# A sandwich layer of attention and gated feed-forward on eight cores: where the first loads come from and when, the spacing of the weight conversions, single tiles of the down weights, and a later scale in the second layer norm

## The chip, the cores and the metric

The kernel runs on the 8 cores of one Trainium2 chip. Each core has its own two of the 16 sequences and computes alone; the cores exchange nothing, but share the memory. The time of a run is the device time in microseconds (us) of the slowest core. Engines are named TensorE (PE in the profile; PEld is its weight load), VectorE (DVE), ScalarE (ACT), GpSimd (POOL) and SyncE (SP). Each engine works through its own queue in order, and an instruction at the head of a queue that waits for a semaphore holds up all behind it. DMA transfers are issued by SP, ACT and POOL from the same queues as their other instructions.

## The reference

For each of 16 sequences of 2048 rows by 1024, in float32 (the layer norms have no scale or shift):

```python
def _L0_attn_ref(x, Mq, Mk, Mv):            # B, C = 16, 2048; H = 8 heads, K = 64, V = 128
    q = (x @ Mq).reshape(B, H, C, K)
    k = (x @ Mk).reshape(B, H, C, K)
    v = (x @ Mv).reshape(B, H, C, V)
    scores = jnp.einsum('bhqk,bhck->bhqc', q, k).reshape(B * H, C, C)
    att = jax.nn.softmax(scores / jnp.sqrt(jnp.float32(K)), axis=1)
    att4 = att.reshape(B, C, H, C)
    out = jnp.einsum('bqhc,bhcd->bqhd', att4, v)
    return out.reshape(B, C, H * V)
def _L0_ffn_ref(x, w_gate, w_up, w_down):   # weights int32, times 1/127
    gate = jnp.einsum('bsd,hd->bsh', x, wg)
    up = jnp.einsum('bsd,hd->bsh', x, wu)
    h = jax.nn.silu(gate) * up
    return jnp.einsum('bsh,dh->bsd', h, wd)
x = x + _layernorm(_L0_attn_ref(_layernorm(x), Mq, Mk, Mv))
x = x + _layernorm(_L0_ffn_ref(_layernorm(x), w_gate, w_up, w_down))
```

The reshapes don't transpose, so a "head" is a block of 256 rows, and the softmax runs over the queries of a block. That makes the attention 16 independent groups a core, of 256 rows each, and the feed-forward can begin on a block of 512 rows when two groups are done.

## The kernel before

**Tiles and stages.** A core's 4096 rows are 32 tiles of 128 rows (T, n) and 8 blocks of 512 (blk, n). Three stages overlap on TensorE. The *projections* take a block of the normed and transposed input (`xnT`) and make queries and keys (`qk_unit`, into the staging tiles `qst` and `kst`) and values (`v_unit`, into `vst`), which are stored to memory (`qk_d`, `v_d`). The *attention* walks 256 steps K, 16 to a group G: `s_unit` makes scores with four matmuls into S, ScalarE takes the exponential (line 490) with the sums, VectorE scales the value tile by their reciprocals (`v_scale`, lines 500 and 501), and `av_unit` multiplies both into O (eight matmuls for each half c). The *feed-forward* takes blocks of 512 rows: for each of 24 hidden tiles (ht) a gate unit and an up unit of eight matmuls (F from `x2T` and `wgu`), with tanh on ScalarE (line 610) and two products on VectorE (lines 614 and 637, the latter into `hT`), then 16 parts of down units (F from `wd_sb` and `hT`). The first blocks of projections run alone; from block 4 on attention units are woven in; then the feed-forward runs with the remaining attention beside it.

**Order.** One Python pass emits everything into the engines' queues. `P.now` is a planned time; each unit of TensorE advances it (`P.tick`, `P.spent`, 0.216 us for a matmul of 512 columns), `P.later(d, f)` emits f at the first tick that is at least d later, and `run_side` weaves in attention units. So a planned time decides only the order in the queues; the chip runs each queue as its waits allow. All matmuls that go through `P.mm` show line 71, all DMAs that go through `P.dma` line 75, the transposing ones line 78.

**Around the change.** `load_x` (line 265) loads an input tile into one of four buffers `xl`, tiles 0 to 7 from SP's queue, later ones from ScalarE's; tile T + 4 is loaded when tile T has been normed (`ln1`, line 270), and waits for the first half of the key weights. The attention's residual needs the same input again: `load_x1` (line 461) loads it into `x1`, the first four tiles from ScalarE's queue, in `s_unit` at t = 12. `load_qk` (line 445) brings a group's queries and keys (512 KB, and two quarters of 128 KB for the other partition half) from `qk_d`, `load_v` (line 456) a value tile half (128 KB), both from SP's queue; group 0's loads and the first twelve value halves are issued after the projections of blocks 0 to 3 (line 826), group 1's in `s_unit`. The gate and up weights come as integers; `convert` (line 782) lets GpSimd's queue rewrite one hidden tile of them as bfloat16 in memory (`gu_bf`), behind a wait for the TensorE unit that the tables `early_conv` and `later_conv` (lines 813, 814) name; `load_wgu` fetches them for each block, four deep. The down weights are loaded once into `wd_sb` by `load_wd` (line 858), two hidden tiles a DMA, at twelve points of the first block, from GpSimd's queue, each behind a wait for the unit just written.

**The second layer norm.** When a group's output is complete, `half_stats` (line 548) takes its statistics for each half of 128 rows (d), `ln2` (line 555) lets GpSimd make the reciprocal deviation and the shift, and then, by planned delays, `scale` runs on ScalarE (line 564, two instructions), `residual` on VectorE 1.3 later (line 571, two), `stats3` for the next layer norm 4.0 later, and `flip` 4.0 after that, which norms the tile and transposes it into `x2T` by a DMA from SP:

```python
        def scale():
            t = [P.act(lambda e, part=part: e.activation(
                part, part, AF.Identity, bias=nbB[:, s:s + 1], scale=rsB[:, s:s + 1]), shift)
                for part in halves]
            P.later(1.3, lambda: residual(t))
        ...
        P.later(2.2, scale)
```

Of the kernel before, what the change touches and what calls it, by code (L numbers as in the profile page):

```python
# [17 lines left out]
NHT = 24  # L18
EPS = 1e-5
# [101 lines left out]
def build():  # L121
    nc = bass.Bass("TRN2", target_bir_lowering=False, dynamic_dma_scratch_size=16384)
    x_hbm = nc.dram_tensor("x", [NB, 2048, D], F32, kind="ExternalInput").ap()
# [24 lines left out]
    q_x1a = [P.sem(f"q_x1a{i}") for i in range(4)]  # L148
# [113 lines left out]

    xl_tok, xl_free, xn_tok, xn_read, xnT_tok, tp_free, proj_done = {}, {}, {}, {}, {}, {}, {}

    def load_x(T, *waits):
        xl_tok[T] = P.dma("sync" if T < 8 else "scalar", xl[T % 4][:, :],
                          x_hbm[T // 16, 128 * (T % 16):128 * (T % 16 + 1), :],
                          q_xl[T % 4], *waits)

    def ln1(T):  # L270

        s = T % 4
        ready = ln_stats(xl[s], bnA, mvA, vfA, rsA, s, EPS, xl_tok[T])
        busy = xn_read[T - 4] if T >= 4 else None
        ready = ln_shift(mvA, rsA, nbA, s, ready)

        def finish():
            t = xl_free[T] = xn_tok[T] = ln_scale(xn[s], xl[s], rsA, nbA, s, ready, busy)
            if T + 4 < 32:
                load_x(T + 4, t, w_tok["k0"])  # L280

        P.later(2.2, finish)
# [159 lines left out]
    s_done, x1_tok, x1_out, y2_tok = {}, {}, {}, {}  # L442
# [18 lines left out]
    def load_x1(n):  # L461
        x1_tok[n] = P.dma("scalar" if n < 4 else "sync", x1[n % 8][:, :],
                          x_hbm[n // 16, 128 * (n % 16):128 * (n % 16 + 1), :],
                          q_x1a[n] if n < 4 else q_x1[n % 8],
                          x1_out[n - 8] if n >= 8 else None, *(ramp_idle if 4 <= n < 8 else ()))

    def s_unit(K):
        G, t = K // 16, K % 16
        s_at[0] = P.now
        if t == 0 and G + 1 < 16:  # L470
            load_qk(G + 1)
# [83 lines left out]
    def ln2(G, d, stats):  # L555
# [30 lines left out]
        P.later(2.2, scale)  # L586
# [182 lines left out]
    load_w("k1", 2, wk, mk_hbm, 512, (4, 4), (0, 512))  # L769
    P.tick(1.75)  # L770
# [42 lines left out]
    early_conv = {22 + 5 * c: c for c in range(8)}  # L813
    later_conv = {(4 + u // 16, u % 16): 8 + c for c, u in enumerate(4 + 7 * c // 2 for c in range(16))}
    for u, unit in enumerate(first + rest, 16):
        if u in turn_at:
            turn(turn_at[u])
        if u in norm_at:
            ln1(norm_at[u])
        unit()  # L820
        if u in early_conv:
            convert(early_conv[u], ("c_tensor", P.count["c_tensor"]))
        P.tick(4 * MM)
    o_free += [bank_free["O0"], bank_free["O1"]]
    s_first += [tp_free[18], tp_free[19]]
    load_qk(0)
    for K in range(6):
        for c in range(2):
            load_v(K, c)
# [28 lines left out]
    def load_wd(c, *waits):  # L858
        src = bass.AP(wd_hbm.tensor, 2 * c * 131072, [[1024, 128], [131072, 2], [1, 1024]])
        dst = bass.AP(wd, 2 * c * 1024, [[NHT * 1024, 128], [1024, 2], [1, 1024]])  # L860
        wd_tok[:] = [P.dma("gpsimd", dst, src, q_wd, *ramp_idle, *waits)]

    first_block = {}
    for c in range(12):
        first_block[6 + 4 * c // 3] = lambda *w, c=c: load_wd(c, *w)
# [9 lines left out]
    for n in range(NBLK):  # L875
        for ht in range(NHT):
            for unit in (gate_unit, up_unit):
                unit(n, ht)
                P.spent(4 * MM, 0.5)
            if n == 0 and ht in first_block:  # L880
                first_block[ht](("c_tensor", P.count["c_tensor"]))
        for j in range(4):
            for part in range(4):
                down_unit(n, j, part)
                P.spent(6 * MM, 0.5)
# [36 lines left out]
```

How the kernel before makes its waits and increments, by code:

```python
                def body(eng, ops=self.ops[name]):  # L105
                    seen = {}
                    for waits, fn, inc, amt in ops:
                        for s, v in waits:
                            if seen.get(s, 0) < v:
                                seen[s] = v
                                eng.wait_ge(self.h[s], v)
                        if fn is None:
                            continue
                        made = fn(eng)
                        if inc is not None:
                            made.then_inc(self.h[inc], amt)
```

## Time and profile before

| | |
|---|---|
| time, median of 3 runs | 1738.67 us (1735.37 to 1741.79) |
| the profiled execution | 1740.38 us |
| its span on the slowest core (7) | 1738.8 us |
| spans of the eight cores | 1727.4 to 1738.8 us |
| mean granted clock of core 7 | 0.992 |
| TensorE busy | 1656.8 us (95%) |
| VectorE, ScalarE, GpSimd busy | 945.8 (54%), 816.1 (47%), 144.6 (8%) |

The page and the rows below are of one profiled execution, on core 7 where nothing else is said. Times are from the start of that core's span. A busy TensorE is not one at its peak, and the granted clock (PEclk) is a share of full speed: 1.00 is 2.4 GHz, and a stretch with less was in part at the lower level of 1.2 GHz. "Idle before" is the time that the engine stood before an instruction, with the one whose end released it. "DMA" is the mean busy share of the 16 DMA engines, which can come out above 1.

### The profile page before, as it was taken

How to read it: one execution, taken by the hardware profiler on the slowest of the kernel's cores; microseconds unless marked ns; L12 is line 12 of the kernel's file. 1: busy time of each engine (PE TensorE's matmuls, PEld its weight loads, DVE VectorE, ACT ScalarE, POOL GpSimd, SP SyncE). 2: the span in 40 equal slices, each digit the busy share in tenths (PEclk: the TensorE clock that was granted, in tenths of full speed). 3: DMA queues.
4: the chain of work that ended last, by engine and by line, in shares of the span. 5: the costliest groups of instructions: out<-in, count | busy, mean ns of one | idle time of the engine just before them, and what ended most of it. 6: DMA issues, size and time to landing. Idle time of an engine off the chain costs nothing.

```text
span 1738.8 us, 32304 instructions; the slowest of 8 cores (1727.4 to 1738.8 us)
## 1 busy us (share of the span) xinstructions
PE 1656.8 (95%) x11072; PEld 798.8 (46%) x11072; DVE 945.8 (54%) x2131; ACT 816.1 (47%) x985; POOL 144.6 (8%) x271
## 2 busy tenths in 40 slices
PE   5998998999899999999999999999999999999998
PEld 3543444444344444444444444444444444444443
DVE  4433565647355655556565656564656565755433
ACT  3543665655344544555455545554455454542111
POOL 2111111101000000100010001000100010001000
PEclk9999999999899999999999999999999999999999
DMA  8898897879945664466436553755266625651531
GB/s 190 195 213 210 186 216 154 196 217 208 216 141 147 186 184 127 114 202 169 142 104 212 161 161 91 215 159 177 87 203 161 189 86 173 160 159 49 158 97 49
DMA packets 205375, 281.04 MB, mean 162 GB/s; under 512 B 48416, under 2 KB 126240, under 8 KB 205216
## 3 DMA queue, kind: packets, MB, share of 16 engines
q1 hardware_dynamic: 178704, 228.65, 46.1%
q0 software_dynamic: 13968, 23.07, 9.3%
q10 hardware_dynamic: 12544, 27.27, 5.3%
q8 instruction: 92, 1.51, 0.3%
q14 instruction: 67, 0.55, 0.1%
HBM read 260.05 MB, written 46.14 MB: 176 GB/s over the span
## 4 chain that ended last, share of the span: by engine, by line
PE 78%; DVE 8%; issue 4%; ACT 4%; DMA 3%; SPq 1%; POOL 1%; DVEq 0%; ACTq 0%; POOLq 0%
PE F L71 57%; PE O L71 14%; PE S L71 7%; DMA wgu<-gu_bf 2%; ACT E L490 1%; DVE y L531 1%; DVE x L571 1%; DVE bnB L551 1%; ACT y L564 1%; DVE hT L637 1%; DMA wq<-mq 1%; DVE th L614 1%; DVE vt L501 1%; SPq L78 1%; DMA qk<-qk_d 1%
## 5 line engine op out<-in xcount | busy, mean ns | idle before, releaser
L71 PE MATMUL F<-x2T,wgu 128*128 128x512 bf16 x3072 | 764.7, 380 | 22.9 <-DVE hT L637 9.9
L490 ACT ACTIVATE E<-S 128x2048 bf16<-128x2048 f32 x256 | 480.6, 1877 | 555.8 <-PE S L71 555.4
L71 PEld LDWEIGHTS F<-x2T,wgu 128*128 128x128 bf16 x3072 | 260.2, 97 | 367.1 <-issue 165.4
L71 PE MATMUL F<-wd_sb,hT 128*128 128x512 bf16 x1536 | 357.4, 379 | 0.0
L71 PEld LDWEIGHTS O<-vt,E 128*128 128x128 bf16 x4096 | 270.3, 98 | 133.9 <-issue 20.1
L614 DVE SCALAR_TENSOR_TENSOR th<-th,F 128x512 f32<-128x512 f32 x192 | 132.0, 688 | 360.8 <-ACT th L610 360.7
L71 PE MATMUL O<-vt,E 128*128 128x128 bf16 x4096 | 312.0, 219 | 10.5 <-DVE vt L501 5.6
L71 PEld LDWEIGHTS F<-wd_sb,hT 128*128 128x128 bf16 x1536 | 141.6, 98 | 167.9 <-issue 23.3
L501 DVE TENSOR_SCALAR vt<-vt,rsx 128x512 bf16<-128x512 bf16 x512 | 166.4, 349 | 47.8 <-DVE rsx L500 47.8
L71 PE MATMUL S<-qk 64*128 64x512 bf16 x1024 | 156.8, 385 | 13.0 <-ACT E L490 10.1
L531 DVE TENSOR_TENSOR y<-y,O 128x512 f32<-128x512 f32 x192 | 122.9, 681 | 65.9 <-PE O L71 65.9
L610 ACT ACTIVATE th<-F 128x512 f32<-128x512 f32 x192 | 113.7, 592 | 77.9 <-PE F L71 69.9
L637 DVE TENSOR_TENSOR hT<-th,F 128x512 bf16<-128x512 f32 x192 | 131.0, 682 | 20.9 <-PE F L71 20.4
L71 PE MATMUL F<-wv,xnT 128*128 128x512 bf16 x384 | 93.3, 379 | 4.2 <-ACT kst L319 3.4
L71 PEld LDWEIGHTS S<-qk 64*128 64x128 bf16 x1024 | 29.4, 94 | 123.4 <-issue 123.4
L242 POOL TENSOR_TENSOR rsB<-vfB,mhalf 128x1 f32<-128x1 f32 x64 | 43.2, 675 | 484.2 <-DVE vfB L240 448.9
L677 POOL TENSOR_TENSOR rsC<-vfC,mhalf 128x1 f32<-128x1 f32 x31 | 20.3, 654 | 716.8 <-DVE vfC L675 661.0
L564 ACT ACTIVATE y<-y,nbB,rsB 128x512 f32<-128x512 f32 x64 | 48.7, 808 | 55.5 <-POOL nbB L252 55.2
L260 DVE TENSOR_TENSOR x<-x,y 128x1024 f32<-128x1024 f32 x31 | 37.9, 1223 | 46.2 <-ACT y L256 46.2
L672 DVE BATCH_NORM_STATS2 bnC<-y 128x6 f32<-128x512 f32 x62 | 42.8, 691 | 36.1 <-ACT y L665 34.3
L256 ACT ACTIVATE y<-y,nbC,rsC 128x1024 f32<-128x1024 f32 x31 | 38.4, 1238 | 43.8 <-POOL nbC L252 43.8
L71 PE MATMUL F<-xnT,wk 128*128 128x512 bf16 (+1 forms) x208 | 52.1, 387 | 4.3 <-DVE kst L318 3.4
(76 smaller groups left out, 903.1 us busy)
## 6 DMA issues: line engine op xcount, KB each, us to landing
wgu<-gu_bf SPq DMA_DIRECT2D x192, 512.0 KB, 4.6
vt<-v_d SPq DMA_DIRECT2D x512, 128.0 KB, 2.9
out<-x SPq DMA_DIRECT2D x31, 512.0 KB, 3.2
x<-x SPq DMA_DIRECT2D x28, 512.0 KB, 5.6
xl<-x ACTq DMA_DIRECT2D x24, 512.0 KB, 9.4
gu_bf<-gu POOLq DMA_DIRECT2D x24, 512.0 KB, 9.6
qk<-qk_d SPq DMA_DIRECT2D x16, 512.0 KB, 5.4
wd_sb<-wd POOLq DMA_DIRECT2D x12, 512.0 KB, 10.7
```

The lines of the kernel that those rows point to most:

```text
L71: "tensor", lambda t: t.matmul(out, lhsT, rhs, start=start, stop=stop),
L242: return P.pool(lambda g: g.tensor_tensor(rs[:, s:s + 1], vf[:, s:s + 1], mhalf[:, 0:1], AL.pow), t, const_done)
L256: return P.act(lambda a: a.activation(dst[:, :], y[:, :], AF.Identity, bias=nb[:, s:s + 1], scale=rs[:, s:s + 1]), *waits)
L260: return P.dve(lambda v: v.tensor_tensor(xt[:, :], xt[:, :], y[:, :], AL.add), *waits)
L490: lambda s: s.activation(to, S[:, :], AF.Exp, scale=0.125, accum_out=accx[:, K % 16:K % 16 + 1]),
L501: vs_tok[K, c] = P.dve(lambda v: v.tensor_scalar(v_[:, :], v_[:, :], r, None, AL.mult), rs_tok[K], v_tok[K, c])
L531: t = P.dve(lambda v, d=d, part=part: v.tensor_tensor(part, part, O[d][:, :], AL.add), done, y2_tok[u, d])
L564: t = [P.act(lambda e, part=part: e.activation(part, part, AF.Identity, bias=nbB[:, s:s + 1], scale=rsB[:, s:s + 1]), shift) for part in h ...
L610: tanh = P.act(lambda s: s.activation(t_[:, :], F[0][:, :], AF.Tanh, scale=1.0 / 254.0), done, th_read[i - 1] if i else None, *(() if i el ...
L614: bank_free["F0"] = gated[i] = P.dve(lambda v: v.scalar_tensor_tensor(t_[:, :], t_[:, :], 1.0, F[0][:, :], AL.add, AL.mult), tanh)
L637: lambda v: v.tensor_tensor(dst, t_[:, :], F[1][:, :], AL.mult), done, gated[i],
L672: b = P.dve(lambda v: v.bn_stats(bnC[:, o:o + 6], y[:, lo:lo + 512]), t)
```

## The change

- The first four input tiles are loaded into `x1` itself, where the residual finds them; `load_x1` does nothing for them. Tiles 4 to 7 are loaded right after the second half of the key weights has been issued, still behind the wait for the first half; the loads behind `ln1` begin with tile 8 and lose that wait.
- `load_qk(0)` and `load_qk(1)` are written after unit 50 of the first projections, and the first six value tiles' halves c = 0 after units 54, 56 and 58; only the halves c = 1 stay behind the projections.
- The eight early conversions are written after units 22, 25, 29, 32, 36, 39, 43 and 46, before after 22, 27, 32, ... 57; the sixteen later ones start four units later and come every 3.3 units, before every 3.5.
- In `ln2` the delay ahead of `scale` is 3.4, before 2.2.
- The down weights are loaded by 24 DMAs of one hidden tile each, spread over the gate and up units 3 to 41 of the first block, before by 12 of two tiles after the up units of hidden tiles 6, 7, 8, 10, ... 20.

```diff
--- before.py
+++ after.py
@@ -145,7 +145,6 @@
     q_w = [P.sem(f"q_w{i}") for i in range(5)]
     q_qks = [P.sem(f"q_qks{i}") for i in range(NBLK)]
     q_vs = [P.sem(f"q_vs{i}") for i in range(4)]
-    q_x1a = [P.sem(f"q_x1a{i}") for i in range(4)]
     q_qk = [P.sem(f"q_qk{i}") for i in range(2)]
     q_v = [P.sem(f"q_v{i}") for i in range(12)]
     q_x1 = [P.sem(f"q_x1{i}") for i in range(8)]
@@ -260,24 +259,29 @@
         return P.dve(lambda v: v.tensor_tensor(xt[:, :], xt[:, :], y[:, :], AL.add), *waits)
 
 
+    x1_tok = {}
     xl_tok, xl_free, xn_tok, xn_read, xnT_tok, tp_free, proj_done = {}, {}, {}, {}, {}, {}, {}
 
     def load_x(T, *waits):
-        xl_tok[T] = P.dma("sync" if T < 8 else "scalar", xl[T % 4][:, :],
-                          x_hbm[T // 16, 128 * (T % 16):128 * (T % 16 + 1), :],
-                          q_xl[T % 4], *waits)
+
+        dst, q = (x1[T], q_x1[T]) if T < 4 else (xl[T % 4], q_xl[T % 4])
+        xl_tok[T] = P.dma("sync" if T < 8 else "scalar", dst[:, :],
+                          x_hbm[T // 16, 128 * (T % 16):128 * (T % 16 + 1), :], q, *waits)
+        if T < 4:
+            x1_tok[T] = xl_tok[T]
 
     def ln1(T):
 
         s = T % 4
-        ready = ln_stats(xl[s], bnA, mvA, vfA, rsA, s, EPS, xl_tok[T])
+        src = x1[T] if T < 4 else xl[s]
+        ready = ln_stats(src, bnA, mvA, vfA, rsA, s, EPS, xl_tok[T])
         busy = xn_read[T - 4] if T >= 4 else None
         ready = ln_shift(mvA, rsA, nbA, s, ready)
 
         def finish():
-            t = xl_free[T] = xn_tok[T] = ln_scale(xn[s], xl[s], rsA, nbA, s, ready, busy)
-            if T + 4 < 32:
-                load_x(T + 4, t, w_tok["k0"])
+            t = xl_free[T] = xn_tok[T] = ln_scale(xn[s], src, rsA, nbA, s, ready, busy)
+            if 8 <= T + 4 < 32:
+                load_x(T + 4, t)
 
         P.later(2.2, finish)
 
@@ -439,7 +443,7 @@
 
 
     qk_tok, v_tok, exp_tok, rs_tok, vs_tok, av_tok = {}, {}, {}, {}, {}, {}
-    s_done, x1_tok, x1_out, y2_tok = {}, {}, {}, {}
+    s_done, x1_out, y2_tok = {}, {}, {}
     x2T_tok, s_at, o_free = {}, [0.0], []
 
     def load_qk(G):
@@ -459,15 +463,16 @@
                             v_stored[2 * b + c, t % 2], av_tok[K - 6, c] if K >= 6 else None)
 
     def load_x1(n):
-        x1_tok[n] = P.dma("scalar" if n < 4 else "sync", x1[n % 8][:, :],
-                          x_hbm[n // 16, 128 * (n % 16):128 * (n % 16 + 1), :],
-                          q_x1a[n] if n < 4 else q_x1[n % 8],
+        if n < 4:
+            return
+        x1_tok[n] = P.dma("sync", x1[n % 8][:, :],
+                          x_hbm[n // 16, 128 * (n % 16):128 * (n % 16 + 1), :], q_x1[n % 8],
                           x1_out[n - 8] if n >= 8 else None, *(ramp_idle if 4 <= n < 8 else ()))
 
     def s_unit(K):
         G, t = K // 16, K % 16
         s_at[0] = P.now
-        if t == 0 and G + 1 < 16:
+        if t == 0 and 1 < G + 1 < 16:
             load_qk(G + 1)
         if t == 12:
             load_x1(2 * G)
@@ -583,7 +588,7 @@
             x2T_tok[n] = P.flip(dst, x2[d][:, :], q_x2T[4 * (blk % 2) + jj], t,
                                 *([up_done[blk - 2]] if blk >= 2 else ramp_idle if blk else ()))
 
-        P.later(2.2, scale)
+        P.later(3.4, scale)
 
     up_done = {}
 
@@ -767,6 +772,8 @@
     P.tick(1.75)
     ln1(1)
     load_w("k1", 2, wk, mk_hbm, 512, (4, 4), (0, 512))
+    for T in range(4, 8):
+        load_x(T, w_tok["k0"])
     P.tick(1.75)
     w_ready = [[w_tok["q"]], [w_tok["k0"], w_tok["k1"]]]
     ln1(2)
@@ -810,23 +817,27 @@
     norm_at = {17: 8, 18: 9, 19: 10, 20: 11,
                25: 12, 26: 13, 27: 14, 28: 15, 34: 16, 36: 17, 38: 18, 40: 19}
     turn_at = {24: 8, 25: 9, 26: 10, 27: 11, 33: 12, 34: 13, 35: 14, 36: 15, 49: 16, 51: 17, 53: 18, 55: 19}
-    early_conv = {22 + 5 * c: c for c in range(8)}
-    later_conv = {(4 + u // 16, u % 16): 8 + c for c, u in enumerate(4 + 7 * c // 2 for c in range(16))}
+    early_conv = {22 + 7 * c // 2: c for c in range(8)}
+    later_conv = {(4 + u // 16, u % 16): 8 + c for c, u in enumerate(8 + 10 * c // 3 for c in range(16))}
     for u, unit in enumerate(first + rest, 16):
         if u in turn_at:
             turn(turn_at[u])
         if u in norm_at:
             ln1(norm_at[u])
         unit()
+        if u == 50:
+            load_qk(0)
+            load_qk(1)
+        if u in (54, 56, 58):
+            for K in (u - 54, u - 53):
+                load_v(K, 0)
         if u in early_conv:
             convert(early_conv[u], ("c_tensor", P.count["c_tensor"]))
         P.tick(4 * MM)
     o_free += [bank_free["O0"], bank_free["O1"]]
     s_first += [tp_free[18], tp_free[19]]
-    load_qk(0)
     for K in range(6):
-        for c in range(2):
-            load_v(K, c)
+        load_v(K, 1)
 
 
     main = [0.0]
@@ -856,13 +867,8 @@
     ramp_idle = [proj_done[7], qk_stored[6], qk_stored[7], *(v_stored[p, h] for p in (2, 3) for h in range(2))]
 
     def load_wd(c, *waits):
-        src = bass.AP(wd_hbm.tensor, 2 * c * 131072, [[1024, 128], [131072, 2], [1, 1024]])
-        dst = bass.AP(wd, 2 * c * 1024, [[NHT * 1024, 128], [1024, 2], [1, 1024]])
-        wd_tok[:] = [P.dma("gpsimd", dst, src, q_wd, *ramp_idle, *waits)]
-
-    first_block = {}
-    for c in range(12):
-        first_block[6 + 4 * c // 3] = lambda *w, c=c: load_wd(c, *w)
+        wd_tok[:] = [P.dma("gpsimd", wd[:, 1024 * c:1024 * (c + 1)], wd_hbm[c, :, :], q_wd,
+                           *ramp_idle, *waits)]
 
     UNITS = 2 * NHT + 16
     main = [0.0]
@@ -877,8 +883,10 @@
             for unit in (gate_unit, up_unit):
                 unit(n, ht)
                 P.spent(4 * MM, 0.5)
-            if n == 0 and ht in first_block:
-                first_block[ht](("c_tensor", P.count["c_tensor"]))
+                if n == 0 and 3 <= 2 * ht + (unit is up_unit) <= 41:
+                    at = 2 * ht + (unit is up_unit) - 3
+                    for c in range(24 * at // 39, 24 * (at + 1) // 39):
+                        load_wd(c, ("c_tensor", P.count["c_tensor"]))
         for j in range(4):
             for part in range(4):
                 down_unit(n, j, part)
```

## Rows read from the trace of the kernel before

**Rows 1.** The page's first line: span and cores.

```profile
span 1738.8 us, 32304 instructions; the slowest of 8 cores (1727.4 to 1738.8 us)
```

**Rows 2.** Busy us (x instructions) of each engine in stretches, then PEclk, DMA share, GB/s.

```profile
80.00:110.00 30.00, 30.00 (x165) 14.53 (x163) 12.44 (x28) 16.08 (x19) 6.73 (x15) 1.00 1.00 199
150.00:170.00 20.00, 14.42 (x68) 5.51 (x68) 5.45 (x12) 9.98 (x11) 2.90 (x6) 0.83 0.97 227
355.00:385.00 30.00, 30.00 (x217) 14.33 (x215) 15.52 (x36) 14.40 (x19) 0.00 (x0) 1.00 0.62 187
430.00:470.00 40.00, 31.31 (x200) 13.69 (x199) 14.89 (x35) 13.45 (x16) 3.57 (x5) 0.87 1.03 205
```

**Rows 3.** Waits of PE, 500 to 1510: us in total, times, longest us.

```profile
PE S L71 <- ACT E L490: 10.1, 6, 1.7
PE F L71 <- DVE hT L637: 8.6, 6, 1.7
```

**Rows 4.** Waits of PE, 140 to 500.

```profile
PE F L71 <- DMA wgu<-gu_bf: 9.7, 3, 4.8
PE O L71 <- DVE vt L501: 5.6, 5, 2.0
...
PE F L71 <- ACT kst L319: 3.4, 2, 2.2
PE S L71 <- DMA qk<-qk_d: 2.9, 1, 2.9
...
PE F L71 <- DVE hT L637: 1.4, 1, 1.4
```

**Rows 5.** Instructions in order of time, 689 to 698: start, us, what [idle before].

```profile
689.13 0.61 PE L71 MATMUL S<-qk 64*128 64x512 bf16 x4
...
694.10 1.52 ACT L564 ACTIVATE y<-y,nbB,rsB 128x512 f32<-128x512 f32 x2 [5.07 <-POOL nbB L252]
...
697.62 0.61 PE L71 MATMUL S<-qk 64*128 64x512 bf16 x4 [1.71 <-ACT E L490]
```

**Rows 6.** The same, 783 to 789.

```profile
783.89 1.33 DVE L571 TENSOR_TENSOR x<-x,y 128x512 f32<-128x512 f32 x2
...
785.74 0.68 DVE L234 BATCH_NORM_STATS2 bnB<-x 128x6 f32<-128x512 f32 x1
...
787.54 0.69 DVE L637 TENSOR_TENSOR hT<-th,F 128x512 bf16<-128x512 f32 x1
...
788.38 1.02 PE L71 MATMUL F<-x2T,wgu 128*128 128x512 bf16 x4 [1.36 <-DVE hT L637]
```

**Rows 7.** The same: block 1's last transposed input, and its first gate matmul.

```profile
526.08 1.22 SPq L78 DMA_TRANSPOSE x2T<-x  x1
...
544.17 1.03 PE L71 MATMUL F<-x2T,wgu 128*128 128x512 bf16 x4
```

**Rows 8.** SP's queue in order of time, 0 to 145: start, us, what.

```profile
1.06 25.04 SPq L75 DMA_DIRECT2D xl<-x  x8
141.59 3.83 SPq L75 DMA_DIRECT2D v_d<-vst  x2
```

**Rows 9.** ScalarE in order of time, near 38: the store of block 0's keys.

```profile
38.45 0.38 ACTq L75 DMA_DIRECT2D qk_d<-kst  x1
```

**Rows 10.** DMA issues of the whole span: count, KB each, median us to landing.

```profile
qk_d<-kst ACTq DMA_DIRECT2D x8, 512.0 KB, 9.3
...
wv<-mv POOLq DMA_DIRECT2D x2, 1024.0 KB, 19.4
...
wq<-mq POOLq DMA_DIRECT2D x1, 1024.0 KB, 13.5
```

**Rows 11.** TensorE on core 3 in order of time, near 64.

```profile
63.95 1.89 PE L71 MATMUL O<-wv,xnT 128*128 128x512 bf16 x8 [1.74 <-DMA wv<-mv]
```

**Rows 12.** ScalarE on core 0 in order of time, near 102.

```profile
102.25 3.37 ACTq L75 DMA_DIRECT2D xl<-x  x1
```

**Rows 13.** Chain of waits that ended last, near 436: start, us, what.

```profile
436.00 14.23 DMA wgu<-gu_bf
```

## The prediction

> **What bounds the kernel now.** I read the span first, then the busy time by stretches, then who waited for whom on TensorE, then the instructions in order of time around the longest kinds of stop. The slowest core, 7, spans 1738.8 us [rows 1]; the profiled execution took 1740.4, 1.6 more, and the median of the three runs is 1738.7. I make the sum against 1740.4 and take the 1.7 off at the end. TensorE is the bound: it hardly rests except at stops of one to five microseconds, so what the change is worth is the stops that it removes, less those that it makes, plus what the clock gives back around them.
>
> The stops lie in three places. From 500 to 1510 us there are two kinds, six of each: 10.1 us in which a score matmul waits for the exponential before it, and 8.6 in which a gate matmul waits for the product into hT [rows 3]. Between 140 and 500 they are mixed: 9.7 us for gate and up weights in three stops, 2.9 for the first queries and keys, 5.6 for scaled values, 3.4 for the key evacuation on ScalarE, 1.4 for hT [rows 4]. And the granted clock falls to its lower level for a part of some stretches: 0.83 over 150 to 170 is (1 - 0.83) x 20 = 3.4 us lost, 0.87 over 430 to 470 is 5.2 [rows 2].
>
> **The scale of the second layer norm, 1.2 us later in the plan (line 588).** One line of the diff, and I expect the most of it. The kernel's queues are written in the order of planned times. In the down stage the scale of a query block's second half is due 2.2 us after its statistics, which the plan's steps of 1.3 (six matmuls) round to 2.6: the same step as the next score unit, but just ahead of it, so ScalarE takes it first. The price: the scores are on PE at 689.13, but ScalarE sits 5.07 us waiting for GpSimd's shift, then runs the two scales, then the exponential, and the next score matmul stands 1.71 [rows 5]. With 3.4 instead of 2.2 the due time falls behind that step, the exponential goes first, and the scale waits where nobody needs ScalarE. All six stops of this kind have this form: 6 x 1.7 = -10.1, bounds -10.1 and -5 (half of them, should the scale then stand before the copy of O).
>
> In the gate and up stage the scale keeps its place on ScalarE, but what follows it on VectorE moves. Now the residual of the second half (1.33) and the next statistics (two of 0.68 and two small ones, 1.7) lie ahead of the product into hT, which is late and makes PE wait 1.36 [rows 6]. After the change these 3.06 us come behind that product and ahead of the next one. A hidden tile takes about 5.0 us (217 matmuls in 30 us, 36 to a tile), and VectorE is busy 15.5 of 30 there, 2.6 of 5.0 [rows 2], so the next tile has 2.4 free for 3.06. About 0.3 should stay of each stop: 6 x 1.1 = -6.6. Bounds: -8.6 if all fits, and +5 if the group stands in front of the next product with nothing done ahead.
>
> The same two effects occur once each before 500: the 2.0 stop for scaled values near 335, where the residual stands in front of them on VectorE, -1.8 (the longest of the five in that row), and the 1.4 for hT, -1.1 [rows 4]. Together -2.9, bounds 0 and -3.4. The transposed input of block 1 is issued 18 us ahead of its first use [rows 7], and the later blocks repeat it; only before the last block is the lead short (some 5 us with the landing), and there the plan's rounding gives the delay back or adds one step of 1.3: nothing, bounds 0 and 1.3.
>
> **Queries, keys and half the values ahead.** They leave the place where they hurt: the 2.9 stop at 155 goes [rows 4], and of the 3.4 of clock there I take half, 1.7, since the stop for the key evacuation of 2.2 just behind it stays: -4.6, bounds -2.9 and -6.3. But the loads don't run where they are written. SP's queue has nothing between the input loads that end at 26 us and the value stores at 142 [rows 8], and their only wait is for block 0's stores: the keys' store is issued at 38.45 [rows 9] and such stores land 9.3 later [rows 10]. So they start at 48 us, not at the PE unit 50 behind which they are written, since nothing makes SP wait for that unit. Two of 512 KB with their four quarters of 128 KB, 1.5 MB in all, then run into the value weights, for which TensorE is already waiting on some cores (1.74 on core 3) [rows 11]. The price: the query weights, 1024 KB with the queue almost to themselves, landed in 13.5 us; the value weights, same size, with ScalarE's transfers beside them, in 19.4 [rows 10], 1.44 times. One more queue beside them at the same ratio adds 5.9 if it is there throughout; it is there for most of it, so I take +4.7, and +1.7 for the clock after such a stop: +6.4. Bounds: 0 if the rings have room, +10 if the second weight half waits for all of it and the clock loses 3.4.
>
> The Trainium skill (DMA: Bandwidth & Descriptors, Queues, rings and completion order) says that each engine takes turns packet by packet between the queues that have work. By that rule the early loads take a third of the turns from the value weights at once, which speaks against this part; if instead the queue written first were served first, the part would cost nothing and the sum would be 6.4 lower. The ratio 19.4 to 13.5 agrees with turns.
>
> The values' first six loads wait for block 1's stores and run near 100 us, 0.8 MB, beside the conversions.
>
> **First conversions closer.** Eight are issued at 22, 25, 29, ... 46 instead of every fifth unit to 57, so about two more fall before 110 us, where the DMA engines are already at 1.00 [rows 2]. When the queues are full ScalarE's own issue instructions block it: 3.37 us for one input tile on core 0 [rows 12], behind which evacuations wait. I take +1.5, bounds -1 (the stretch behind becomes emptier) and +6 (two such blocks that reach PE, 2 x 3). GpSimd's later work behind the waits is the input layer norm, whose tiles are needed eight units later: nothing.
>
> **Input tiles kept.** Four ScalarE loads of 512 KB go, whose issues hide beside the attention's exponentials, and would cost PE nothing without that, as no score waits there; the loads of tiles 4 to 7 still wait for the first key weights, as now. Nothing, whichever way.
>
> **Down weights by single tiles.** 24 issues instead of 12, from hidden tile 1 instead of 6 to tile 20 as now. The engines stand at 1.03 while they run and at 0.62 in the 30 us before [rows 2]; gate and up weights then take 14.2 us to land [rows 13], and PE waits 9.7 in three stops, with 5.2 of clock: 14.9. Starting five tiles earlier puts a quarter of the bytes into the emptier stretch, but the end stays crowded: I take half, -7.5, bounds 0 and -14.9. GpSimd now waits at twice as many places for a PE unit of 2.5 us; the layer norm's small operations queue behind that, and the lead of the transposes, 18 us [rows 7], covers it. Without that cover each would cost up to 2.5.
>
> **The sum.** -10.1 - 6.6 - 2.9 - 4.6 + 6.4 + 1.5 - 7.5 = -23.8. 1740.4 - 23.8 = 1716.6, and 1.7 less for the median: 1714.9, I say 1715.
>
> **Rivals.** (a) The rings have room and the down weights free their whole price: wv 0, conversions 0, 14.9 instead of 7.5, all of hT, all clock at 155: -10.1 - 8.6 - 2.9 - 6.3 - 14.9 = -42.8, 1696. For it: the smoothing is right in kind. Against it: TensorE meets the value weights without slack today.
> (b) The first 140 us take it back, and the early loads don't do what they are written for: +10 at the value weights, +6 at the conversions, and no gain at the down weights: -10.1 - 6.6 - 2.9 - 4.6 + 16 = -8.2, 1730.5. For it: 1.00 of the engines and the 1.74 stop. This is also what the rule of turns, named above, makes most of.
> (c) Slower: on VectorE the two halves' groups fall together in front of one product into hT, or of a scaled value. Then 6.1 us of extra work meet 2.4 free, each of the 14 places (12 and the two before 500) stops for 3.2 to 3.7 instead of 1.6: +23 to +30 in place of -19.6. With the rest at -4.2: 1757 to 1764. It decides against the kernel when the mean stop passes 2.5 us (14 x 2.5 = 35 against 21 now and 4 gained elsewhere, with half a per cent beyond). Against it: the two halves stay one tile apart in the plan.
>
> **How the numbers follow.** Forecast 0.60, (a) 0.12, (b) 0.22, (c) 0.06. The likeliest gives 1715. With the bounds above, mostly independent, the forecast's own range is about 1701 to 1730; (b) reaches to 1733; so 1701 to 1733 leaves out (c) and most of (a). Half a per cent, 8.7 us, is about what a measurement here can tell from no change: below 1730 is faster. That holds for nearly all of the forecast, (a), and about half of (b): 0.81. Same: 0.13. Slower: 0.06.
>
> **What would show it.** Right: between 500 and 1510 the row for the score matmul's wait for the exponential is gone and that for hT below 2.5 us; no stop for queries and keys at 155; SP issuing them near 48 us, and value weights landing in 22 to 26 us with a PE stop of 2 to 6 near 56 to 65; gate and up weights' wait at 3 to 6. Wrong: steady stops that have only moved; a stop for the value weights under 1 us; PE waiting on ScalarE's evacuations between 85 and 115 for more than 5; a down stage that waits for its weights.

## The result, and the profile after

The kernel after takes 1728.91 us in the median of five runs. Ratios and intervals, here and below, leave out executions in which the cores of a die ran slower at a lower granted clock. Against the kernel before, run on the same chip (1740.54), the ratio is 0.993 with a 95% interval of 0.9914 to 0.9946: 12 us, seven tenths of a per cent, faster. The forecast was 1715; the direction is right and the time lies in the range, but only about half of the forecast gain of 24 is there. The slowest core is 7, as before:

```profile
span 1727.1 us, 32336 instructions; the slowest of 8 cores (1708.9 to 1727.1 us)
```

The waits of TensorE come first, in the same stretches as in [rows 3, 4], on core 7 (us in total, times, longest us). From 500 to 1500:

```profile
PE F L71 <- DVE th L619: 2.3, 7, 0.5
PE F L71 <- DVE rsx L505: 0.4, 2, 0.2
```

Both kinds of stop of [rows 3], 18.7 us together, are gone; 2.7 is left, most of it at `th`, the other of the two products on VectorE. From 140 to 500:

```profile
PE F L71 <- DMA x2T<-x: 2.3, 1, 2.3
...
PE F L71 <- DMA wgu<-gu_bf: 0.9, 1, 0.9
```

Against [rows 4], the gate and up weights fell from 9.7 to 0.9, the wait for queries and keys is gone, and a new one has come, for the transposed input `x2T`. The stretch ahead of these was not worth a group of rows before: from 20 to 140 its longest stop in the kernel before is 1.9.

```profile
PE O L71 <- ACT xnT L305: 3.2, 2, 1.9
```

In the kernel after:

```profile
PE O L71 <- DMA wv<-mv: 11.8, 1, 11.8
PE O L71 <- ACT qst L323: 6.6, 2, 6.4
```

TensorE stands 11.8 us for the value weights and 6.4 for one evacuation of queries. The clock follows. Stretches of core 7, as in [rows 2] (busy us and instructions of each engine, PEclk, DMA share, GB/s):

First two of the kernel before:

```profile
60.00:80.00 20.00, 20.00 (x118) 10.07 (x117) 14.11 (x33) 13.73 (x15) 6.27 (x15) 1.00 0.69 176
110.00:140.00 30.00, 30.00 (x164) 14.58 (x163) 6.02 (x9) 8.75 (x12) 1.64 (x3) 1.00 0.91 194
```

Then the kernel after:

```profile
60.00:80.00 20.00, 8.23 (x29) 3.12 (x27) 5.44 (x13) 5.82 (x6) 2.76 (x8) 0.66 0.76 205
...
110.00:140.00 30.00, 23.61 (x98) 9.91 (x96) 7.26 (x14) 8.54 (x11) 4.11 (x8) 0.89 1.02 218
150.00:170.00 20.00, 20.00 (x100) 9.36 (x99) 5.01 (x9) 4.72 (x8) 0.49 (x1) 1.00 0.26 91
355.00:385.00 30.00, 27.69 (x198) 13.17 (x196) 14.52 (x36) 15.08 (x19) 1.34 (x3) 0.94 0.82 208
430.00:470.00 40.00, 37.51 (x262) 17.46 (x259) 24.72 (x56) 19.60 (x25) 5.84 (x12) 1.00 1.05 204
```

Where [rows 2] had 0.83 and 0.87, at 150 and 430, it is now 1.00; but 60 to 80 has 0.66, 110 to 140 has 0.89 and 355 to 385 has 0.94, all three 1.00 before: a part of each was at the lower level of 1.2 GHz. Not all of that is lost, since TensorE stood for a part of it. What is lost shows in the matmuls, in order of time (start, us, what, idle before):

```profile
60.08 1.89 PE L71 MATMUL O<-wv,xnT 128*128 128x512 bf16 x8
73.74 3.57 PE L71 MATMUL O<-wv,xnT 128*128 128x512 bf16 x8 [11.77 <-DMA wv<-mv]
77.10 3.19 PE L71 MATMUL F<-wv,xnT 128*128 128x512 bf16 x11
...
120.72 3.57 PE L71 MATMUL O<-xnT,wk 128*128 128x512 bf16 x8 [6.39 <-ACT qst L323]
124.08 2.94 PE L71 MATMUL O<-wv,xnT 128*128 128x512 bf16 x8
```

Eight matmuls take 1.89 at full speed and 3.57 behind either stop. Behind the first, 1.7 is lost in the eight and 0.6 in the eleven (11 x 1.89 / 8 = 2.6): 2.3. Behind the second, 1.7 and 1.0: 2.7.

**Milestones.** Which stretch won and which lost can be read from one instruction that occurs equally often in all kernels: ScalarE's exponential E<-S, one for each of the 256 steps. On core 7 the first one of the kernel before, and then that of the kernel after, in order of time (start, us, what, idle before):

```profile
158.94 1.88 ACT L490 ACTIVATE E<-S 128x2048 bf16<-128x2048 f32 x1 [3.33 <-PE S L71]
```

```profile
180.36 1.88 ACT L495 ACTIVATE E<-S 128x2048 bf16<-128x2048 f32 x1 [0.51 <-ACT xn L255]
```

After 180 us of work the new kernel is 21.4 us behind. The start of the first, the 65th and the last exponential, worked out in this way as means over the eight cores of each profiled execution:

| | first | 65th | last | first to 65th | 65th to last |
|---|---|---|---|---|---|
| before | 157.2 | 478.1 | 1545.7 | 320.9 | 1067.6 |
| after | 172.4 | 482.1 | 1532.4 | 309.7 | 1050.3 |
| later scale alone (e1) | 156.9 | 473.1 | 1523.7 | 316.2 | 1050.6 |
| early loads alone (e11) | 165.2 | 484.8 | 1551.7 | 319.6 | 1066.9 |
| after, scale as before (e3) | 171.8 | 486.0 | 1553.8 | 314.2 | 1067.8 |
| after, loads behind the value weights (e2) | 164.2 | 473.6 | 1523.8 | 309.4 | 1050.2 |
| after, conversions as before (e4) | 168.4 | 479.1 | 1529.2 | 310.7 | 1050.1 |
| after, down weights as before (e5) | 173.2 | 486.6 | 1537.0 | 313.4 | 1050.4 |
| after, earlier flip (e6) | 172.3 | 478.7 | 1528.8 | 306.4 | 1050.1 |
| after, e2, e4 and the flip (e7) | 155.1 | 461.3 | 1511.5 | 306.2 | 1050.2 |
| e7, conversions close again (e8) | 164.5 | 470.7 | 1520.9 | 306.2 | 1050.2 |
| e7, down weights as before (e9) | 155.8 | 467.5 | 1518.2 | 311.7 | 1050.7 |
| e7, loads as before (e10) | 156.4 | 465.3 | 1515.4 | 308.9 | 1050.1 |

The change loses 15.2 us ahead of the first exponential, wins 11.2 from there to the 65th, and 17.3 from there to the last. The forecast had +3.3 (6.4 + 1.5 - 4.6), -10.4 (2.9 and 7.5) and -16.7 for these three. The first stretch is wrong by 12 us, on core 7 by 18, and that is the whole of the miss. The other two came out near what was told, the middle one partly by luck: it holds a loss of 3.4 us at `x2T` that the forecast had at nothing (e6 below), and gains that are larger than forecast.

### The profile page after: what moved, and what is told of

The parts are those of the page before. It is cut to its first block, busy times and chain, and to the rows that moved or that the text cites. A ratio compares the mean times of both kernels' runs of the same rounds, so it can differ in the third digit from the quotient of the medians.

```text
span 1727.1 us, 32336 instructions; the slowest of 8 cores (1708.9 to 1727.1 us)
## 1 busy us (share of the span) xinstructions
PE 1655.6 (96%) x11072; PEld 797.4 (46%) x11072; DVE 944.6 (55%) x2131; ACT 815.9 (47%) x985; POOL 145.5 (8%) x283
## 4 chain that ended last, share of the span: by engine, by line
PE 83%; DVE 6%; DMA 3%; issue 3%; ACT 2%; ACTq 1%; SPq 0%; DVEq 0%; POOL 0%; POOLq 0%
PE F L71 61%; PE O L71 14%; PE S L71 7%; DMA wv<-mv 2%; ACTq L75 1%; DVE x L576 1%; DVE th L619 1%; DMA wgu<-gu_bf 1%; ACT E L495 1%; DVE vt L506 1%; DVE y L536 1%; DVE hT L642 1%; DMA x<-x 1%; ACT th L615 0%; DVE bnB L556 0%
## 5 line engine op out<-in xcount | busy, mean ns | idle before, releaser
L71 PEld LDWEIGHTS O<-vt,E 128*128 128x128 bf16 x4096 | 269.6, 98 | 131.5 <-issue 17.2
L642 DVE TENSOR_TENSOR hT<-th,F 128x512 bf16<-128x512 f32 x192 | 131.0, 682 | 21.2 <-PE F L71 21.1
L241 POOL TENSOR_TENSOR rsB<-vfB,mhalf 128x1 f32<-128x1 f32 x64 | 38.8, 607 | 450.6 <-DVE vfB L239 408.4
L71 PEld LDWEIGHTS F<-wv,xnT 128*128 128x128 bf16 x384 | 35.0, 99 | 43.5 <-issue 12.6
```

What stands on the lines that cost most here:

```text
L71: "tensor", lambda t: t.matmul(out, lhsT, rhs, start=start, stop=stop),
L241: return P.pool(lambda g: g.tensor_tensor(rs[:, s:s + 1], vf[:, s:s + 1], mhalf[:, 0:1], AL.pow), t, const_done)
L642: lambda v: v.tensor_tensor(dst, t_[:, :], F[1][:, :], AL.mult), done, gated[i],
```

## The experiments

The theory after the comparison: the later scale is worth more than the whole gain, and the loads brought forward and the closer conversions give back half of it before 140 us, by a late second half of the value weights and by ScalarE blocked in its own DMA issues. The first rival: the late value weights need the closer conversions or the input tiles 4 to 7 too, and the loads alone cost little. The second: the later scale is worth no more than the 12 that came out. Each ratio below is to the kernel before on the same chip, with its 95% interval of some 0.002 to 0.003 either way; times in us worked out from ratios are ratio x 1740, and a difference between two of them is good to some 4 or 5 us. The runs were made on three chips, so they are compared by their ratios. The milestones say where.

**The later scale.** Alone in the kernel before:

```diff
-        P.later(2.2, scale)
+        P.later(3.4, scale)
```

> The kernel before with one line changed: the delay ahead of the second layer norm's scale is 3.4 instead of 2.2. Theory A (the later scale alone takes the two steady kinds of stop away, 10.1 + 8.6 us between 500 and 1510, and leaves small stops of about 2.5 in their place): the two rows fall to under 3 us together, the stop for scaled values near 335 goes, and about 15 to 16 us are gained, less 2 to 5 if the first block's transposed input now lands after its use as in the changed kernel: 1725 to 1728. Rival B (the steady stops went because the loads of the ramp moved everything): the rows keep 10.1 and 8.6, time within 3 us of before. Rival C (the stop for the transposed input at 366 of the changed kernel comes from the early loads, not from the later scale): no such stop here, and 1722 to 1725.

Measured: 1715.72, ratio 0.9865 (0.9845 to 0.9885), -23.5 us, some 10 more than I had expected; this one line is faster than the whole change. And the change without it:

```diff
-        P.later(3.4, scale)
+        P.later(2.2, scale)
```

> The changed kernel with the delay ahead of the scale put back to 2.2. Theory A (the later scale is worth 15 us and costs 2 to 5 at the first block's transposed input): the rows of waits between 500 and 1510 are again 10.1 and 8.6, the stop at 366 is gone, the time is 12 to 16 above the changed kernel, 1741 to 1745, so without it the change would be no gain or a loss. Rival B (the ramp's changes took the steady stops away): 1726 to 1731. Rival C (the stop at 366 is not the scale's): it stays, and the time is 1744 to 1748.

Measured: 1749.82, ratio 1.0067 (1.0051 to 1.0083): the rest of the change makes the kernel slower, by a little more than I had expected. Both waits of [rows 3] are back, 500 to 1500:

```profile
PE S L71 <- ACT E L495: 10.2, 6, 1.7
PE F L71 <- DVE hT L642: 7.1, 5, 1.6
```

In the table e1 wins 17.0 from the 65th exponential on, and e3 loses all of that. From 140 to 500, e1's slowest core shows what else the later scale does:

```profile
PE F L71 <- DMA wgu<-gu_bf: 3.2, 1, 3.2
...
PE S L71 <- DMA qk<-qk_d: 2.7, 1, 2.7
PE F L71 <- DMA x2T<-x: 2.6, 1, 2.6
```

The wait for `x2T` is there without any other part of the change (2.3 to 2.9 on all eight cores) and on no core of e3, so the later scale makes it. The wait for gate and up weights is smaller already, with a mean over the cores of 4.6 against 6.6 in the kernel before. The second rival falls.

**Early loads.** In the kernel after, made to wait for the second half of the value weights:

```diff
-    def load_qk(G):
+    def load_qk(G, *more):
...
-        buf, ready = qk[G % 2], [qk_stored[G // 2], s_done.get(16 * (G - 2) + 15)]
+        buf, ready = qk[G % 2], [qk_stored[G // 2], s_done.get(16 * (G - 2) + 15), *more]
...
-            load_qk(0)
-            load_qk(1)
+            load_qk(0, w_tok["v1"])
+            load_qk(1, w_tok["v1"])
```

> The changed kernel, with the first two groups' queries and keys waiting for the landing of the second half of the value weights. Theory A (their 1.5 MB take the turns of the value weights): the stop of 11.8 us at 62 falls to under 2, the lower clock behind it goes (6.9 us), and the time is 15 to 20 us below the changed kernel, 1709 to 1714; the stop for the query evacuation near 114 falls with it if it was a consequence of the delay. Rival B (the value weights are late for another reason, such as the input tiles 4 to 7 written ahead): stop and time as in the changed kernel, 1727 to 1730. Rival C (the loads only move their damage to the input tiles behind): the stop at 62 goes, but PE waits 8 us or more between 85 and 125, and the gain is under 8.

Measured: 1714.77, ratio 0.9866 (0.9851 to 0.9881), 11 us better than after and less than the 15 to 20 that I had expected. SP's queue on core 7, after and then e2 (start, us, what):

```profile
48.10 4.19 SPq L75 DMA_DIRECT2D qk<-qk_d  x6
```

```profile
62.00 3.56 SPq L75 DMA_DIRECT2D qk<-qk_d  x6
```

The second half of the value weights, in the chain of waits that ended last, after, and then the issues of DMAs in after and in e2 (count, KB each, median us to landing):

```profile
42.51 31.09 DMA wv<-mv
```

```profile
wv<-mv POOLq DMA_DIRECT2D x2, 1024.0 KB, 25.3
```

```profile
wv<-mv POOLq DMA_DIRECT2D x2, 1024.0 KB, 20.2
```

With the queries and keys 14 us later, the value weights land in 20.2, near the 19.4 of [rows 10], and on e2's slowest core TensorE waits 1.1 for them. What is left from 20 to 140 there:

```profile
PE tp L301 <- ACT xnT L309: 5.4, 1, 5.4
PE O L71 <- ACT xnT L309: 2.5, 2, 1.2
PE O L71 <- DMA wv<-mv: 1.1, 1, 1.1
```

The 5.4 is ScalarE again, standing in an issue, this time of a value store (7.43 us).

The 1.5 MB are less than what moved in the longer time. From the issue of the second half to its landing, on core 7, before and then after (columns as above):

```profile
42.57:62.20 19.63, 18.36 (x147) 13.42 (x146) 7.31 (x18) 6.45 (x12) 1.77 (x3) 1.00 1.03 233
```

```profile
42.51:73.60 31.09, 18.19 (x141) 12.73 (x138) 10.88 (x25) 10.97 (x15) 4.20 (x9) 0.86 1.04 253
```

At these rates 4.6 and 7.9 MB moved, 3.3 more. ScalarE issues four input tiles, 2 MB, from 62 to 69 in both kernels: before, the value weights have landed by then; after, the tiles run beside them. So the late half probably meets the next loads too. No run moved those tiles, so that share is not shown by itself.

The early loads alone, in the kernel before:

```diff
+        if u == 50:
+            load_qk(0)
+            load_qk(1)
+        if u in (54, 56, 58):
+            for K in (u - 54, u - 53):
+                load_v(K, 0)
```

(what stood behind the projections and in `s_unit` for these loads is taken out, as in the change)

> This is the kernel before with one part of the change: queries, keys and the first value halves written into the projections, with no added wait. My theory: by themselves they make a stop of 8 to 14 us for the second half of the value weights and cost the clock behind it, 10 to 18 us in all, less the 3 to 5 gained at 155: 1746 to 1756, ratio 1.004 to 1.010. Rival: the harm needs the closer conversions or the input tiles 4 to 7 issued together; alone the loads cost what the prediction said, and the ratio is 0.998 to 1.003 with a stop of 2 to 6 us.

Measured: 1749.17, ratio 1.0047 (1.003 to 1.0065), +8.2 us. The stop for the value weights is 4.4 to 14.1 by core, 11.9 on the slowest:

```profile
PE O L71 <- DMA wv<-mv: 11.9, 1, 11.9
```

So the stop needs neither the closer conversions nor the input tiles, and the first rival falls. On three cores (7.5, 5.7 and 4.4) it was below the 8 that I had named.

**Conversions.** In the kernel after, spaced as before:

```diff
-    early_conv = {22 + 7 * c // 2: c for c in range(8)}
+    early_conv = {22 + 5 * c: c for c in range(8)}
```

> The changed kernel with the early conversions at every fifth unit again (22 to 57). Theory A (the closer conversions fill the queues, so that ScalarE's issue of an input tile blocks for 10 us near 110 and PE waits 6.4 at 114, with 3.4 of clock): the stop at 114 falls to under 2 and the time is 6 to 10 below the changed kernel, 1719 to 1723. Rival B (the block is what the late value weights leave behind, whatever the spacing): the stop at 114 stays at 4 or more and the time is within 3 of the changed kernel. The stop of 11.8 at 62 stays by both.

Measured: 1719.27, ratio 0.9898 (0.9876 to 0.992), 5.6 us better than after, with the two intervals just touching. ScalarE on core 7, after, in order of time (idle before in brackets):

```profile
109.75 10.14 ACTq L75 DMA_DIRECT2D xl<-x  x1
119.98 0.59 ACT L323 CAST qst<-O 128x512 bf16<-128x512 f32 x1 [10.31 <-issue]
```

The issue of one input tile holds ScalarE for 10.14 us, and the evacuation that stands behind it is what TensorE waited 6.4 for. In after the longest such issue is 9.8 to 12.0 on four cores; in e4 it is at most 4.5 on any, and on its slowest core the stop for `qst` is gone, while that for the value weights stays (13.2 on the slowest core). So the stop at 114 is the conversions', and the one at 62 is not. A DMA share near 1 doesn't make such an issue by itself: from 80 to 110 the kernel before has 1.00 [rows 2], and its longest issue on ScalarE before 140, on any core, is 4.9. What in the queues sets the length is not shown here.

**All of the ramp.** The wait at `x2T`, near 366 in after, has its cause on SP's queue:

```profile
361.83 0.38 SPq L75 DMA_DIRECT2D v_d<-vst  x1
362.30 2.16 SPq L78 DMA_TRANSPOSE x2T<-x  x1
```

```profile
368.36 1.73 PE L71 MATMUL F<-x2T,wgu 128*128 128x512 bf16 x4 [2.31 <-DMA x2T<-x]
```

The last transpose of block 0 now stands behind a store of values. In the kernel before it went ahead of the store, 7.1 us before its first reader:

```profile
344.51 1.24 SPq L78 DMA_TRANSPOSE x2T<-x  x1
346.58 0.38 SPq L75 DMA_DIRECT2D v_d<-vst  x1
```

```profile
351.60 1.02 PE L71 MATMUL F<-x2T,wgu 128*128 128x512 bf16 x4 [0.80 <-ACT vst L319]
```

In after, VectorE had the tile normed at 360.2, and the transpose was issued 2.1 later, when the store that waited for its own data had gone:

```profile
359.39 0.81 DVE L245 TENSOR_SCALAR x<-x,mvB,rsB 128x1024 bf16<-128x1024 f32 x1
```

For block 0 alone the `flip` was moved back:

```diff
-            P.later(4.0, lambda: flip(ready))
+            P.later(2.8 if G == 1 else 4.0, lambda: flip(ready))
```

> The changed kernel with the delay ahead of the transposing step 2.8 instead of 4.0 for group 1 alone, so that the second transpose of the first block stands ahead of the 1 MB value store on SP's queue again. Theory A (the stop of 2.3 to 6.7 us for the transposed input at the first block's start is made by that place behind the store): the stop falls to under 1 on all cores, the transpose is issued 2 us earlier or more, and with the clock behind it 3 to 7 us are gained: 1722 to 1726. Rival B (the chain of the layer norm itself ends later and the place on SP doesn't matter): the stop stays at 2 or more, 1726 to 1730.

Measured: 1724.50, ratio 0.99 (0.9879 to 0.992), 5 us better than after, the intervals just touching. On core 7 the same two stand the other way round, and the wait for `x2T` is at most 1.9 on any core (mean 0.9), 5.2 in after (mean 3.2). I had expected less than 1 on all. Most of the difference is in the landing: behind the store the transpose took 5.5 to 8.8 us to land, ahead of it 4.4 to 6.1. In the table e6 wins 3.4 from the first to the 65th exponential and nothing else.

```profile
351.98 1.23 SPq L78 DMA_TRANSPOSE x2T<-x  x1
353.47 0.44 SPq L75 DMA_DIRECT2D v_d<-vst  x1
```

The edit also brings the norming on VectorE forward, by the same 1.2 of planned time.

The edits of e2, e4 and e6 together:

> The changed kernel with three repairs: queries and keys wait for the value weights, early conversions at every fifth unit as before, the transpose ahead of the value store. Theory A (three separate prices): the first repair alone gave 14 us, the second 10, the third should give 4: 1699 to 1703, no stop over 2.5 us between 20 and 500. Rival B (the first two share their price, since the crowded queues behind the late value weights are what the conversions meet): 1704 to 1710. Rival C (queries and keys at 62 now delay the input tiles): a stop of 3 or more between 80 and 125.

Measured: 1703.82, ratio 0.9789 (0.9768 to 0.9811), 37 us faster than before and 25 faster than after: the best of all, better than both kernels. Its slowest core from 20 to 140:

```profile
PE O L71 <- ACT xnT L309: 2.6, 2, 1.4
PE O L71 <- DMA wv<-mv: 1.5, 1, 1.5
PE tp L301 <- ACT xnT L309: 1.3, 1, 1.3
PE O L71 <- ACT qst L323: 0.2, 1, 0.2
```

No stop there is longer than 1.5, and the first exponential comes at 155.1, ahead of the kernel before and 17.3 ahead of after: more than e2's 8.2 and e4's 4.0 together, so while one of the two causes stays, a part of what the other cost stays too. The time falls between what I had expected for separate prices and for a shared one; the next run decides. The same with the conversions close again (the edits of e2 and e6 alone):

> As the run with three repairs, but with the conversions as close as in the changed kernel. Theory A (the closer conversions have a price of their own, by ScalarE's blocked issue near 90 of 4 to 7 us and the clock behind it): 6 to 9 us above the run with three repairs, with PE waiting 4 or more for ScalarE's copy near 91. Rival B (they only hurt behind late value weights): within 2.5 us of it, no such wait.

Measured: 1712.35, ratio 0.9828 (0.9802 to 0.9855), 6.8 us behind e7 by the ratios and 9.4 at the first exponential, where all of it lies. On its slowest core ScalarE stands 9.65 us in one issue, and TensorE from 20 to 140:

```profile
PE O L71 <- ACT qst L323: 6.1, 2, 5.9
PE O L71 <- DVE vst L322: 4.0, 1, 4.0
```

**Down weights.** Loaded as before (12 DMAs of two tiles), in the kernel after and in e7; the edit is the diff's part on `load_wd` taken back:

```diff
-                if n == 0 and 3 <= 2 * ht + (unit is up_unit) <= 41:
...
+            if n == 0 and ht in first_block:
+                first_block[ht](("c_tensor", P.count["c_tensor"]))
```

> The changed kernel with the down weights loaded as before, by 12 transfers of two tiles from hidden tile 6. Theory A (the spread over more of the first block, by single tiles, is worth about half of the 14.9 us lost there): PE's wait for gate and up weights is back at 6 to 10 us with some lower clock behind, and the time is 5 to 10 above the changed kernel, 1734 to 1739. Rival B (the first block was relieved by other parts, such as conversions that end earlier or the later scale): the wait stays under 3 and the time is within 3 of the changed kernel, 1727 to 1732.

Measured: 1731.99, ratio 0.9951 (0.9933 to 0.9969). That is 3.7 us behind after, with intervals that overlap: by itself inconclusive. The table has the same 3.7 from the first to the 65th exponential, as a mean over the cores.

> This is e7_qk_conv_flip with the down weights loaded as in the kernel before (12 DMAs of two tiles). My theory: single tiles take away waits for gate and up weights of 3 to 6 us on every core and some clock behind them, so without them the time is 5 to 10 us above e7's 1704 (ratio to before 0.982 to 0.985), and TensorE shows those waits again between 410 and 470. Rival: the 3 us that undoing it in the changed kernel cost is all that it is worth: ratio 0.979 to 0.981.

Measured: 1712.01, ratio 0.984 (0.9817 to 0.9863), 8.9 behind e7, and here the intervals don't touch; the table puts 5.5 of it from the first to the 65th exponential. On its core 6 the waits are back (1.4 to 7.6 by core, none in e7):

```profile
PE F L71 <- DMA wgu<-gu_bf: 7.6, 3, 3.3
```

**Early loading, once it waits.** e7 with the loads behind the projections:

> This is e7_qk_conv_flip with the first queries, keys and values loaded behind the projections, as in the kernel before. My theory: loading them ahead of the end of the projections, once it waits for the value weights, is worth the one stop of 2.9 us near 155 and half the clock beside it, so the time is 2 to 5 us above e7's 1704 (ratio 0.980 to 0.982) and the stop is there again. Rival: moved ahead they still cost as much as they save in the crowded stretch before 140; then the ratio is e7's or below, 0.979 or less, and the stop at 155 is bought with stops before 140 that are absent here.

Measured: 1707.65, ratio 0.9813 (0.979 to 0.9837), 4 us behind e7, but the intervals overlap. The stop for queries and keys is on all eight cores again (0.3 to 2.5; core 7 below), and none is there in e7, so the sign is likely right and the size is not settled; the table puts the same 4.0 ahead of the 65th exponential.

```profile
PE S L71 <- DMA qk<-qk_d: 2.5, 1, 2.5
```

## Why the prediction was right in part, and where it failed

**Right: the second layer norm.** The two scale places were told as they came: in after the exponential goes first and the scale behind it, near 692:

```profile
692.75 1.88 ACT L495 ACTIVATE E<-S 128x2048 bf16<-128x2048 f32 x1 [1.25 <-PE S L71]
694.67 1.52 ACT L569 ACTIVATE y<-y,nbB,rsB 128x512 f32<-128x512 f32 x2
```

The price of six places (16.7) stands against 17.0 in e1 and 17.3 in after. The 0.3 that I let stay at each group on VectorE is there too, at the other product: `hT` has no stop left, and `th` has seven of 0.2 to 0.5 (2.3 together, 0.5 before). Rival (c), the groups falling together on VectorE, didn't occur. Between the first and the 65th exponential e1 wins 4.7 where I had 2.9, the new stop for `x2T` taken off already.

**Right: the wait at 155, and the waits for gate and up weights.** Both are gone. For the down weights I took half of 14.9, of which 5.2 was clock. The waits went nearly to nothing, as at the optimistic end, and the time that this is worth is 8.9 by the ratio and 5.5 by the table in e7, where nothing else is late, and 3.7 in after. So 7.5 was a fair size for a wrong reason: the 5.2 counted the lower level also while TensorE stood; the matmuls there were only some 3.6 longer than at full speed. In e9 the waits have a mean of 4.2 over the cores, and the stretch between the first and the 65th exponential is 5.5 longer than in e7, which leaves 1.3 for the clock.

**Wrong: the value weights, +6.4 with bounds 0 and +10.** The mechanism, the place (SP issuing at 48) and the sign were as told, the landing of 25.3 in the median lies in the 22 to 26 named, and still the term was too small. The step that failed is the one from the median to the wait. I took one addition, 5.9, for both halves of the value weights. (I called it the same ratio, but it is the same difference: 1.44 times 19.4 would have added 8.5.) What ended the wait was the second half alone, written last, and it bore all the delay. Over the cores the first half took 16.4 to 19.8 us before and 16.1 to 21.1 after; the second took 17.2 to 21.1 before and 25.1 to 33.3 after. On core 7 that is 31.1 against 19.6, 11.5 more, and the stop is 11.8. The other possibility that I named, that the loads cost nothing, falls with e11. The clock is the smaller part: 2.3 behind the stop, where I had 1.7 with 3.4 as the worst. Together 14.1 on core 7, beyond the bound. Alone the early loads cost 8.2 net by e11, while I had +1.8 (6.4 less the 4.6 at 155).

**Wrong: the conversions, +1.5 with bounds -1 and +6.** I named ScalarE's own issues as the danger, and priced one by the 3.37 of [rows 12]. The kernel before has longer ones already, 4.89 on the same core 0. With the conversions closer the same kind of instruction took 10.14 on core 7, and 6.4 of it reached TensorE, with 2.7 of clock behind. Undoing it gains 5.6 in after and 6.8 in e7's setting (4.0 and 9.4 at the first exponential): about the upper bound. Both prices were taken in proportion from rows of a stretch that still went through, although the DMA engines stood at 1.00 there already [rows 2].

On core 7 these add up: 11.8 + 2.3 + 6.4 + 2.7 is 23.2, less the 2.9 of stop that went at 155 it is 20.3; the first exponential is 21.4 late. It is rival (b)'s ramp, dearer than I made it, with the forecast's gains behind. One of the signs that I had named for a wrong forecast is there too, TensorE waiting on ScalarE's evacuations for more than 5, near 114.

**Wrong: the transposed input, 0.** I looked at the lead in block 1, where it is 18 us [rows 7], and in the last block, but not in block 0, where it was some 7 and a store of values stood next in the queue. The later scale moved the last transpose behind that store: 2.3 to 5.2 of stop on seven cores, worth 5 us by e6's ratio and 3.4 by the table. That the moved step's queue must be looked at in each block, the first above all, is what I left out.

By the runs the change is -23.5 (scale, the `x2T` stop within it), +8.2 (loads), +5.6 (conversions) and -3.7 (down weights): -13.4, and the measured ratio says -12.2. Two of these prices are taken in the kernel before and two in the one after, and each is good to 4 or 5, so an agreement this close is partly luck. The input tiles kept and the sixteen later conversions were not run by themselves; no stop in any trace points to them.

## What to carry to other kernels

Price a new load in a crowded stretch by the transfer that is waited for and was written last, not by the mean of its kind; here the half that was still under way bore the whole delay. Before loading ahead, look for what the place where the load will really be issued (its waits, not its line) has in flight; one wait that lets a needed weight land first turned +8 into a likely gain. Where a planned delay is moved, follow each step behind it through every queue in every block, the first one too.

## What the runs showed of the hardware that was not expected

- A DMA's issue on ScalarE took 10.14 us (up to 11.95 on core 4) where most take 0.35, with the DMA engines at 1.02 in that stretch; all else on ScalarE stood behind it. Spacing the conversions brought the longest down to 4.5 (e4).
- 1.5 MB from one more queue, started 5.6 us after a transfer of 1 MB on another, lengthened that one from 19.6 to 31.1 us on core 7, while the 1 MB ahead of it stayed at 19.5 (19.1 before).
- The granted clock of a stretch goes on being counted while TensorE stands. Over 60 to 80 it was 0.66, which by (1 - 0.66) x 20 would be 6.8 us; the matmuls behind the stop of 11.8 us lost 2.3. A loss of clock is read from the durations of the matmuls, not from the mean of a stretch with a stop in it.
